# Context spread on the chip, ternary rounding and projections re-ordered, and four score bank pairs in a four-stage decoder kernel

### What is the reference?

```python
# 1  gated long convolution over the 256 features axis, 16 channels of 8x8 outer products
kv  = einsum('bhil,bhjl->bijhl', ctx, ctx)
out = irfft(rfft(kv, 512) * rfft(ssm_kernel, 512))[..., :256] + kv * D
x  += tanh(g_xattn[0]) * einsum('bijhl,bhil->bjhl', out, layernorm(x))
# 2  ternary SwiGLU: w -> clip(round(w / mean|w|), -1, 1) * mean|w|, hidden 682
x  += tanh(g_ffn[0]) * (silu(h @ w1q.T) * (h @ w3q.T)) @ w2q.T
# 3  cross attention to ctx, 32 heads of 8, RMS-normed queries and keys
x  += tanh(g_xattn[1]) * (softmax(q @ k.T / sqrt(8)) @ v)
# 4  16 experts of hidden 176 (top 4 by sigmoid score) and a shared one, silu(h1 * h2) @ w2
x  += tanh(g_ffn[1]) * (shared + routed)
```

### What was edited?

The context is sent as it is, beside `x`, and three engines spread it into `kbd` by multiplying with a 0/1 column: two of four parts on ScalarE, one on VectorE, one on GpSimd. The first weighing no longer waits for the diagonal term, but for 32 of its columns a group. The second half of the turned values has a bank of its own, and three blocks are gathered before it is copied. Rounding the first weight halves is three GpSimd steps (for `w3` the last is on VectorE), the comparisons are taken apart and moved, and the key projection moves from before the ternary matmuls to behind the transposes of `g`, with what hangs on it. Score pieces use four bank pairs and six exponential buffers. Some `keep_warm` runs are longer or shorter.

```diff
-PBUF = 3
-RINGS = (0, 2, 6)
+PBUF = 6
+RINGS = 4
@@ score_banks
-            b = RINGS[p % PBUF]
+            b = 2 * (p % RINGS)
@@ sync: order of the loads
-            sp.dma_start(pk[:, 0:PK_FIRST], pack[:, 0:PK_FIRST]).then_inc(s_x, 16)
-            sp.dma_start(kbd[:, 0:KB_FIRST], kbd_in[:, 0:KB_FIRST]).then_inc(s_kbd, 16)
+            sp.dma_start(pk[:, 0:PK_CTX], pack[:, 0:PK_CTX]).then_inc(s_x, 16)
+            sp.dma_start(pk[:, PK_CTX:PK_GATES], pack[:, PK_CTX:PK_GATES]).then_inc(s_ctx, 16)
             sp.dma_start(lags, toe_in).then_inc(s_toe, 16)
-            sp.dma_start(kbd[:, KB_FIRST:], kbd_in[:, KB_FIRST:]).then_inc(s_kbd2, 16)
             ...
-            sp.dma_start(ctxp, wkv_in).then_inc(s_wkv, 16)
             load_ternary(2, 0)
             load_ternary(2, 1)
+            sp.dma_start(ctxp, wkv_in).then_inc(s_wkv, 16)
@@ gpsimd
+            def floored(w):
+                pool.wait_ge(pool_units, w + 1)
+                nc.gpsimd.tensor_scalar(a, a, -ROUND, -1.0, ALU.add, ALU.max).then_inc(pool_floor, 1)
             def ternary(w):
-                pool.wait_ge(clamped, w + 1)
-                nc.gpsimd.tensor_scalar(tern[w][:, a], wraw[w][:, a], 1.0, -ROUND, ALU.mult, ALU.add).then_inc(tern_pool, 1)
+                pool.wait_ge(pool_floor, w + 1)
+                nc.gpsimd.tensor_scalar(tern[w][:, a], wraw[w][:, a], 1.0, 1.0, ALU.mult, ALU.min).then_inc(tern_low, 1)
             rsqrt(0, 1)
+            pool.wait_ge(s_ctx, 16)
+            nc.gpsimd.tensor_scalar(spread_to(2), ctx_blocks, sel[:, 2:3], 0.0, ALU.mult, ALU.add).then_inc(spread_pool, 1)
@@ scalar
+            for h in range(2):
+                nc.scalar.activation(spread_to(h), ctx_blocks, ACT.Copy, scale=sel[:, h:h + 1]).then_inc(spread_act, 1)
             ...
-            nc.scalar.copy(vbd[:, KB_FIRST:KB_FIRST + 4 * P], ps[:, V0_BANK, 0:4 * P])
-            nc.scalar.copy(vbd[:, KB_FIRST + 4 * P:], ps[:, V1_BANK, 0:NB * P - KB_FIRST - 4 * P]).then_inc(v_ready, 1)
+            nc.scalar.copy(vbd[:, KB_FIRST:], ps[:, V1_BANK, 0:NB * P - KB_FIRST]).then_inc(v_ready, 1)
             ...
+            act.wait_ge(pv_done, PIECES_A)      # behind the exponentials
+            nc.scalar.copy(pvT[:, (VT - 1) * P:VT * P], ps[:, OV_BANKS[VT - 1], PV_COLS]).then_inc(pvT_last, 1)
@@ vector
+            nc.vector.tensor_scalar(spread_to(CG - 1), ctx_blocks, sel[:, CG - 1:CG], None, ALU.mult).then_inc(spread_dve, 1)
             ...
-            dve.wait_ge(diag_added, 1)          # before the first weighing
             ...
-            clamp(0)
-            masks(0)
+            below_mask(0)
             ...                                  # x1, center(1), inverse(1)
-            masks(1)
-            clamp(1)
+            ternary_high(0)
             ...                                  # xl1
+            below_mask(1)
             ...                                  # var[1]
-            nc.vector.tensor_reduce(nss[0], ksq...)
+            ceiling(1)
+            ternary_high(1)
             ...                                  # rs1, fs_a
             inverse(2)
+            below_mask(2)
             ...                                  # g, both parts
-            clamp(2)
-            masks(2)
+            ternary_high(2)
@@ tensor
-            keep_warm(7, 6)
-            ...
-            turn_values(0, 3, V0_BANK).then_inc(vT_done, 1)
-            keep_warm(7, 2)
+            keep_warm(7, 9)
+            ...                                  # waits for the four spread parts
+            turn_values(0, 4, V0_BANK).then_inc(vT_done, 1)
             ...
-            turn_values(3, 7, V0_BANK)
-            turn_values(7, 8, V1_BANK).then_inc(vT_done, 1)
+            turn_values(4, 8, V1_BANK).then_inc(vT_done, 1)
             weight_sums(0)
+            for b in range(3):
+                gather(b)
             pe.wait_ge(v_ready, 2)
-            for b in range(NB):
+            for b in range(3, NB):
                 last = gather(b)
             weight_sums(1)
-            pe.wait_ge(s_wkv, 16)
-            projection(0, K_BANK).then_inc(kproj_done, 1)
+            keep_warm(7, 3)
             ...                                  # transposes of xc[1]
-            keep_warm(0, 2)
+            keep_warm(7, 2)
             ...                                  # ternary matmuls, keep_warm(7, 1) at three places; transposes of g
-            keep_warm(0, 4)
+            projection(0, K_BANK).then_inc(kproj_done, 1)
+            keep_warm(1, 1)
             ...                                  # down; the 8 key transposes move from here to behind q
-            keep_warm(3, 2)
+            keep_warm(3, 4)
             ...
-            keep_warm(6, 8)
+            keep_warm(6, 4)
             ...
-            scores(0); scores(1); values(0); values(1); scores(2); values(2); values(3)
-            scores(3); values(4); values(5); turn(0); values(6); turn(1); values(7); keep_warm(3, 1); turn(2)
-            keep_warm(3, 9)
+            scores(0); scores(1); scores(2) after exp 2; scores(3) after exp 4; from exp 5 on
+            values(0..4); turn(0); values(5); values(6); values(7); turn(1); turn(2)
+            keep_warm(7, 8)
             ...
-            keep_warm(3, 3)
+            keep_warm(3, 1)
```

More of the change, by code:

```diff
@@ L71, with build @@
 ROUND = 1.5 * 2.0 ** 23
-PK_X, PK_EYE = 0, D
-PK_FIRST = D + P
-PK_GATES = PK_FIRST
+PK_X, PK_CTX = 0, D
+PK_SEL = PK_CTX + D
+PK_EYE = PK_SEL + CG
+PK_GATES = PK_EYE + P
 PK_BIAS = PK_GATES + 4
 PK_COLS = PK_BIAS + NE
-KB_FIRST = 3 * P
+KB_FIRST = 4 * P
 SM_Q, SM_G = 0, KD * D
 SM_COLS = SM_G + KD * NE
-def build(nc, kbd_in, pack, toe_in, w1, w3, w2, wkv_in, small_in, shared_in, pairs_in, out):
+def build(nc, pack, toe_in, w1, w3, w2, wkv_in, small_in, shared_in, pairs_in, out):
     stack = ExitStack()
@@ L101, in build @@
         x0 = pk[:, PK_X:PK_X + D]
+        ctx = pk[:, PK_CTX:PK_CTX + D]
+        sel = pk[:, PK_SEL:PK_SEL + CG]
         ident = pk[:, PK_EYE:PK_EYE + P]
@@ L220, in build, with spread_to @@
         OUT_BANK, V0_BANK, V1_BANK = 4, 4, 5
[L221 to L224, removed]
+        T_BANK, SUM_BANK, K_BANK, V_BANK = 5, 6, 0, 5
+        LN2_BANKS, LN3_BANK = (7, 4), 6
+        Q_BANK, QT_BANKS, KT_BANKS = 2, (4, 5), (0, 7)
+        OV_BANKS, PV_COLS = (1, 0, 3), slice(2 * P, 3 * P)
+        def spread_to(h):
+            return kbd.rearrange("p (b h s) -> p b h s", h=CG, s=SB)[:, :, h, :]
+        ctx_blocks = ctx.rearrange("p (b s) -> p b s", s=SB)
         def two(bank):
@@ L284, in build @@
                                                             sem("kz_ready"))
+        ksq_done = sem("ksq_done")
         kT_done, keys_taken = sem("kT_done"), sem("keys_taken")
@@ L290, in build @@
         qTr_done, qT_dve, qT_act = sem("qTr_done"), sem("qT_dve"), sem("qT_act")
+        pvT_last = sem("pvT_last")
         score_done, exp_done, pv_done, pvT_ready, ov_done = (sem("score_done"), sem("exp_done"), sem("pv_done"),
@@ L350, in rsqrt, with units @@
                 nc.gpsimd.tensor_tensor(rstd[n], var[n], nhalf, ALU.pow).then_inc(rstd_ready, 1)
-            def to_units(w):
+            def units(w):
                 pool.wait_ge(inv_ready, w + 1)
@@ L372, in _ @@
             last.then_inc(vz_ones, 1)
-            to_units(0)
+            units(0)
+            floored(0)
             ternary(0)
-            to_units(1)
-            ternary(1)
+            units(1)
+            floored(1)
             rsqrt(1, 2)
@@ L380, in _ @@
             nc.gpsimd.memset(g[:, HID:HB * P], 0.0).then_inc(g_pad, 1)
-            to_units(2)
+            units(2)
+            floored(2)
             ternary(2)
@@ L422, in keys_from @@
                 act.wait_ge(kT_done, c + 1)
-                nc.scalar.copy(keys[:, c], ps[:, c, :].rearrange("p (j m) -> p j m", j=4)).then_inc(keys_taken, 1)
+                nc.scalar.copy(keys[:, c], ps[:, KT_BANKS[c], :].rearrange("p (j m) -> p j m", j=4)).then_inc(keys_taken, 1)
             half = HB // 2
@@ L429, in _ @@
                                ps[:, 6 + i, 0:half * P].rearrange("p (j t) -> p j t", j=half)).then_inc(gh_done, 1)
+            act.wait_ge(kproj_done, 1)
+            nc.scalar.activation(ksq, ps[:, K_BANK, 0:D], ACT.Square).then_inc(ksq_done, 1)
+            nc.scalar.copy(kraw, ps[:, K_BANK, 0:D]).then_inc(k_taken, 1)
             nc.scalar.preload_act_table_set("natural_log_exp_and_others")
@@ L435, in _ @@
             nc.scalar.activation(nry[0], nrv[0], ACT.Exp, scale=-0.5).then_inc(krs_done, 1)
+            act.wait_ge(xcT_done, 2)
+            nc.scalar.copy(xr2[:, 0, :], ps[:, LN2_BANKS[0], 0:P]).then_inc(xr2_act, 1)
             act.wait_ge(vz_ones, 1)
@@ L442, in _ @@
             last.then_inc(v_taken, 1)
[L443 to L446, removed]
             act.wait_ge(q_done, 1)
             nc.scalar.activation(qsq, q_at, ACT.Square).then_inc(qsq_done, 1)
+            keys_from(0)
             act.wait_ge(qss_done, 1)
@@ L453, in _ @@
```

(187 more changed lines are left out.)

27 lines of the change are left out of this document (9 added, 18 removed).

### What does the profiler show before the change?

How to read it: one execution, slowest core, us unless ns; L and a number is a source line. 1 busy time by engine, 2 the same in 40 slices (tenths; PEclk the granted TensorE clock), 3 DMA queues, 4 the chain that set the end, 5 groups by cost and what they waited for, 6 DMA issues and landing times.

```text
span 84.3 us, 1472 instructions; the slowest of 8 cores (82.1 to 84.3 us)
## 1 busy us (share of the span) xinstructions
PE 75.8 (90%) x567; PEld 60.7 (72%) x567; DVE 37.4 (44%) x102; ACT 33.8 (40%) x76; POOL 10.8 (13%) x28
## 2 busy tenths in 40 slices
PE   4899199999999869986899999999999999999970
PEld 4787099489899769964558966676868676779840
DVE  0310778598847977330147657332224041323020
ACT  6020047700692774436883134416064242535400
POOL 7020700443444500000000200000000000000000
PEclk9999999999999999999999999999999999999999
DMA  1968999999999999999995100000000000000001
GB/s 26 202 172 269 320 266 297 352 336 317 350 339 326 343 343 321 335 325 359 347 324 222 46 0 0 0 0 0 0 0 0 8 0 0 0 0 0 0 0 62
DMA packets 3318, 13.93 MB, mean 165 GB/s; under 512 B 496, under 2 KB 880, under 8 KB 2544
## 3 DMA queue, kind: packets, MB, share of 16 engines
q1 hardware_dynamic: 3312, 13.84, 51.5%
HBM read 13.71 MB, written 0.13 MB: 164 GB/s over the span
## 4 chain that ended last, share of the span: by engine, by line
PE 74%; DMA 8%; DVE 6%; ACT 4%; issue 3%; SPq 1%; POOL 1%
PE ps L938 24%; PE ps L964 12%; DMA lags<-in_lags 8%; PE ps L734 6%; PE ps L757 5%; PE ps L815 4%; PE ps L869 3%; PE ps L954 3%; PE ps L748 3%; PE ps L773 2%; ACT pexp L460 2%; PE ps L837 2%; PE ps L883 2%; PE ps L767 2%; PE ps L740 2%
## 5 line engine op out<-in xcount | busy, mean ns | idle before, releaser
L938 PE MATMUL ps<-wpair,xr 128*128 128x352 f32 x64 | 20.2, 461 | 0.0
L938 PEld LDWEIGHTS ps<-wpair,xr 128*128 128x128 f32 x64 | 11.6, 190 | 5.3
L734 PE MATMUL ps<-ones 128*128 128x128 f32 x78 | 12.8, 316 | 1.1 <-DVE ones L563 1.1
L734 PEld LDWEIGHTS ps<-ones 128*128 128x128 f32 x78 | 11.7, 228 | 1.3 <-DVE ones L563 1.1
L964 PE MATMUL ps<-wpair,gt 128*128 128x256 f32 x44 | 10.8, 379 | 0.0
L964 PEld LDWEIGHTS ps<-wpair,gt 128*128 128x128 f32 x44 | 8.2, 190 | 2.0
L691 DVE TENSOR_TENSOR pr<-ps,s 128x352 f32<-128x352 f32 x8 | 4.2, 524 | 10.5 <-PE ps L938 10.5
L482 ACT ACTIVATE sg<-pr,rs3sq 128x352 f32<-128x352 f32 x8 | 4.7, 590 | 8.1 <-DVE pr L691 8.1
L540 DVE TENSOR_TENSOR weighed_s<-ps,lags 128x1024 f32<-128x1024 f32 (+7 forms) x8 | 5.5, 749 | 4.7 <-POOL lags L367 3.9
L701 DVE TENSOR_TENSOR gg<-sg,prob 128x352 f32<-128x352 f32 x8 | 4.2, 525 | 7.1 <-ACT sg L482 6.9
L393 ACT ACTIVATE tern<-wf 128x682 fp32r<-128x682 f32 (+1 forms) x6 | 4.8, 802 | 6.3 <-DMA wf<-in_w 6.3
(11 more groups left out here) (142 smaller groups left out, 100.3 us busy)
## 6 DMA issues: line engine op xcount, KB each, us to landing
wpair<-in_pairs SPq DMA_DIRECT2D x6, 1088.0 KB, 24.3
wpair<-in_pairs SPq DMA_DIRECT2D x2, 960.0 KB, 19.8
wf<-in_w SPq DMA_DIRECT2D x4, 341.0 KB, 9.7
wf<-in_w SPq DMA_DIRECT2D x2, 384.0 KB, 12.3
ctxp<-in_wkv SPq DMA_DIRECT2D x1, 640.0 KB, 10.8
wshared<-in_shared SPq DMA_DIRECT2D x1, 608.0 KB, 32.2
lags<-in_lags SPq DMA_DIRECT2D x1, 576.0 KB, 6.8
kbd<-in_apart SPq DMA_DIRECT2D x1, 320.0 KB, 7.8
```

The costliest lines, as they stand in the source:

```text
L734: nc.tensor.matmul(ps[:, bank, 0:cols].rearrange("p (r n) -> p r n", n=P), ones, ones.unsqueeze(1).broadcast_to([P, cols // P, P]), start= ...
L938: last = nc.tensor.matmul(hbank(c, w)[:, 0:HE if c == SHARED else C2], a, b, start=n == 0, stop=n == len(terms[w]) - 1)
```

### How long did it take before?

| | |
|---|---|
| time, median of 3 | 86.39 us (85.78 to 86.58) |
| the profiled execution: time; span of its slowest core | 86.09 us; 84.3 us |
| spans of the eight cores | 82.1 to 84.3 us |
| busy: TensorE, VectorE, ScalarE, GpSimd | 75.8, 37.4, 33.8, 10.8 us |
| granted TensorE clock of the slowest core | 1.00 |
| HBM read | 13.71 MB, from 1 to about 47 us |
| share of the chain that ended last: TensorE, DMA, VectorE, ScalarE | 74%, 8%, 6%, 4% |
| experts (stage 4) on TensorE | 48.4 to 81.6 us |

### What was expected?

One chain through four stages, with the experts from 48.4 us unchanged, so the gain is their earlier start: 0.3 + 0.75 + 1.2 - 1.3 + 1.1 - 0.2 + 1.1 + 0.7 = 3.65 us, so 82.7 us, range 81.0 to 85.0.

### Did it help?

New time over old: 1.0395, so slower.

The changed kernel takes 89.48 us (89.14 to 89.72, 4 runs) against 86.09 us for the kernel before: a ratio of 1.0395, 95% interval 1.0348 to 1.0442. It is slower, where 82.7 us was forecast. Some executions of any of these kernels show a lower granted clock on some cores and take longer; the ratios and their intervals leave those out, the times, which are medians of all runs, do not.

A forecast was written before the change was run, and what follows sets the result against it.

The forecast's parts named there:

- the one on the ternary halves: Stage 2: key projection leaves before the ternary matmuls, 1.2 us; comparisons give back 1.3; clamp and mask leave, 1.1.
- the two parts of `g`: Before the down matmuls: both parts expected only about 1.0 us earlier in all, 1.3 us of earlier gains lost.
- VectorE's comparisons: Second-half comparisons of w1 after the residual, those of w3 and a ceiling step behind them: 1.3 us lost.
- The rival that was named: TensorE held at 1.2 GHz through stage 2 and first experts: costs about 4.5 us, 87.2 us; slower by over 1% 0.05.
- the diagonal and the value copies: Convolution: diagonal addition leaves the path, 0.3 us net of a second weighing; first gathers cover two value copies, 0.75 us.
- 1.2 us won for the key projection: Before the ternary matmuls: 1.92 us projection replaced by three warm matmuls of about 0.7 us, gaining 1.2 us.
- won behind `g`: Between `g` and the down matmuls: clamp and mask (0.55 and 0.54 us) leave the path, 1.1 us.
- 1.1 us for the exponentials: With four bank pairs exponentials run back to back; a 0.41 us pause coming three times goes, about 1.1 us.
- the turns and shorter warm runs: Up to the router: last value copy, turn and shorter warm runs give about 0.7 us.
- the key copy ahead of the query's logarithm: On ScalarE, before the query's logarithm: the key copy costs 0.2 us.
- The forecast's reading of the key and value projections: Four projection matmuls took 1.92 us at 20 us, 1.02 at 26.5: TensorE went from 1.2 to 2.4 GHz between.

### Why was the prediction wrong?

**The main cause.** The change gave GpSimd's rounding passes pairs of functions that it runs three times more slowly: add-max and multiply-min took 2.5 to 2.8 us a pass, where the multiply-add passes of before took 0.8 to 1.2 us. There are five such passes, in GpSimd's order one behind the other. The first two end at 19.4 us and hold TensorE's first ternary matmul until 19.5 us, for which it waits 2.7 us; the third ends at 22.8 us and holds the matmuls of the second weight; the last two end at 33.0 us and hold the down matmuls until 33.2 us, 3.0 us later than before. With the three passes a weight kept and only the functions paired otherwise (min-max, then multiply-add), the same kernel took 81.7 us instead of 89.5; with the old rounding put back, 81.6 us. The slow passes alone, put into the kernel before, made it 93.3 us.

**The step that failed** was the one on the ternary halves. The forecast said that the two parts of `g` would come about 1.0 us earlier, held back only by VectorE's comparisons, and that dropping VectorE's clamp would bring the down matmuls another 1.1 us forward. It gave the work that left VectorE no price on GpSimd at all, as if a new pair of functions cost what the pair in the profile did. The profile of before has rows for multiply-add on GpSimd, and none for add-max or multiply-min, so no row bore out that price. From the residual of stage 1 to the down matmuls the forecast had 1.0 us less; the changed kernel took 7.7 us more (18.0 against 10.3 us, table below). The change put an operation that had no row in the place of one that had, and that should have widened the range and been the rival.

**The rival that was named**, TensorE held at its lower clock, with 87.2 us, was half seen. The granted clock did fall to 0.50, the 1.2 GHz level, behind both waits, but as a consequence of them. With warm matmuls in those waits the granted clock stayed at 1.00 from 18 to 39 us and the kernel took 88.2 us: about 1.3 us of the loss is the clock's, 1.1 us of it between the down matmuls and the experts (18.1 against 17.1 us).

**The rest of the forecast.** Without the slow pairs the change takes 4.9 us off (86.47 to 81.60), where 3.65 us was forecast. The slowest cores alone mislead on where it comes from, so these are medians over the eight cores of each profiled execution, in us:

| stretch | before | changed | changed, warm matmuls in the waits | changed, old rounding | changed, min-max pair | forecast |
|---|---|---|---|---|---|---|
| to the residual of stage 1 | 18.6 | 14.5 | 14.2 | 14.8 | 14.8 | 1.05 less |
| from there to the down matmuls | 10.3 | 18.0 | 18.1 | 10.7 | 10.1 | 1.0 less |
| from there to the experts | 18.1 | 18.1 | 17.1 | 16.8 | 17.1 | 1.6 less |

- Convolution: 1.05 us was forecast for the diagonal and the value copies, and 3.8 us came (18.6 against 14.8). 0.8 us of it is the lag table, whose first use was at 8.5 us before and at 7.7 us (medians) with the changed order of loads; the forecast had no term for it. The clock is not the main part: on cores whose 64 gathering matmuls took 2.2 us, the residual came at 17.6 to 18.0 us before and at 14.0 to 15.2 us with the old rounding put back; on the other cores, where they took 3.2 to 4.1 us, at 18.5 to 19.1 and at 15.7 to 16.1 us. No run separates the edits of this stage.
- From the residual to the down matmuls: the forecast had 1.2 us won for the key projection, 1.3 us lost to VectorE's comparisons and 1.1 us won behind `g`, 1.0 us in all. With the old rounding the stretch took 0.4 us more than before, with the min-max pair, where the clamp does leave VectorE, 0.3 us less. The slowest core of the profile of before took 11.1 us there and the other seven 10.3 to 10.5, so a comparison of slowest cores makes this stretch look like a gain of 0.6 us.
- From the down matmuls to the experts: 1.1 us for the exponentials, 0.7 us for the turns and shorter warm runs, 0.2 us lost to the key copy ahead of the query's logarithm, so 1.6 us less. It was 1.3 us with the old rounding (18.1 against 16.8).

So of the rest the convolution was sized far too small and the other two stretches too large. That the kernels with cheap passes ended inside the forecast range is luck in part. The five slow passes, with the fall of the clock behind them, cost about 8 us (89.48 against 81.60 and 81.72).

### What carries over to other kernels?

Before work moves to another engine, look for a row of that engine with the same operation, pair of functions included; where there is none, price it by a single operation in an idle stretch of the kernel, which here would have shown 0.77 against 2.5 us. When TensorE's clock falls behind a wait, ask first what the wait is for: filling it with warm matmuls brought 1.3 us, making the passes cheap about 8 us. On a chain of in-order passes the price of one pass counts once for each in the queue, and also for what stands behind them (the `pow` of the variance, whose input was ready at 18.0 us, waited behind the second weight's passes until 22.7 us). And compare stretches over all cores, not in the slowest core alone: it can be slowest for a reason of its own.

### What did the runs show of the hardware?

GpSimd's `tensor_scalar` on 128x682 float32, alone in an otherwise idle stretch of the engine: multiply-add 0.77 us, add-multiply 0.78, min-max 0.76; max alone 1.96; add-max 2.52, multiply-min 2.51, max-min 2.49, max-add 2.50, add-min 2.50, add-add 2.52, add-subtract 2.52. In place or into another tile, float32 or the rounded type, made no difference (2.51, 2.52). Why these three pairs are fast stays open.

The Trainium skill, GPSIMD Engine Reference, section 4.1 Engine selection, calls elementwise operations of one input "roughly line-rate" on GpSimd. That agrees roughly for the three fast pairs (0.77 us for 682 columns, where VectorE's clamp of the same size took 0.50 us) and not for the others, at 2.5 us; the measurement decides.

GpSimd also ran slower beside VectorE. In the kernel with the old rounding, GpSimd's scaling pass of the first weight, with VectorE on a single-input comparison for part of it, took 0.84 us, and that of the second, started 0.18 us behind a VectorE comparison with two inputs from SBUF, 1.44 us. No run separates the two engines there. The Trainium skill, SBUF — State Buffer, section Who interferes with whom, has such pairs block one another over their shared port; the 0.60 us more agrees with that, and stays small beside the 1.7 us that a slow pair costs.

The granted clock of a core's rows can miss a stretch at the lower level. In the profile of before, two cores show (window and its length; busy us of PE, PEld, DVE, ACT and POOL; granted clock, DMA share, GB/s; core 1, then core 5):

```profile
12.00:15.00 3.00, 2.80 (x30) 2.65 (x27) 2.13 (x5) 1.18 (x6) 0.00 (x0) 0.50 0.99 274
12.00:15.00 3.00, 2.86 (x33) 2.62 (x33) 2.13 (x5) 1.82 (x6) 0.00 (x0) 1.00 0.94 291
```

Both took 4.07 us for the 64 gathering matmuls of that stretch, as core 0 did, whose rows also say 0.50, while cores 3, 4 and 6 took 2.17 us at 1.00. So core 5, the slowest, ran them at the pace of the lower level though its rows say 1.00. The forecast's reading of the key and value projections, 1.92 us at 20 us and 1.02 us at 26.5 us, as the two levels of the clock fits this, but rests on durations and not on that core's clock rows.
